# Features and router rows turned by transposing DMAs in a post-norm block with attention and eight experts

### What is the reference?

```python
def _plucker_lines(p1, p2):
    parts = [p1[..., i] * p2[..., j] - p1[..., j] * p2[..., i] for i, j in _PAIRS]
    lines = jnp.stack(parts, axis=-1)
    n = jnp.linalg.norm(lines, axis=-1, keepdims=True)
    return lines / jnp.maximum(n, 1e-12)
x_prev = jnp.pad(x[:, :-1, :], ((0, 0), (1, 0), (0, 0)))
bg = jnp.concatenate([x, x_prev], axis=-1)
q1 = (bg @ W1_q.T).reshape(B, T, H, 4)       # q2, k1, k2 likewise
q = _plucker_lines(q1, q2).transpose(0, 2, 1, 3)
k = _plucker_lines(k1, k2).transpose(0, 2, 1, 3)
logits = jnp.einsum('bhtc,bhsc->bhts', q, k @ _J6.T) * _SCALE
logits = jnp.where(causal[None, None], logits, -jnp.inf)
attn = jax.nn.softmax(logits, axis=-1)
o = jnp.einsum('bhts,bhsd->bhtd', attn, v)
...
x = _layernorm(x + _L0_attn_ref(x, ...))
logits = jnp.einsum('bsh,eh->bse', x, Wr) + rb
scores, idx = jax.lax.top_k(_sigmoid(logits), TOP_K)
out = shared + sum_e cw[..., e:e + 1] * _expert(x, Wg[e], Wu[e], Wd[e])
x = _layernorm(x + out)
```

### What was edited?

SyncE issues transposing DMAs from SBUF to SBUF in place of TensorE's transposes and the copies out of PSUM: for each batch eight of 128x512 fp16 from `feat` to `qkT` (two for each group of four heads), and four of 128x256 fp16 from `xrow` to `x1T`. They share SyncE's queue with the stores of `x1` and `x1T`. The order of heads in the point tile `p12`, and so in `feat`, becomes groups of four heads ahead of token tiles, so that one DMA finds its columns together. The filler matmuls go. Waits that were on the feature copies are replaced by waits on the DMAs or on the last other user of the PSUM bank. The diff, cut to its core:

```diff
-        p12 = sb_a("p12", [P, 2, 2, NT, H, 4])
+        p12 = sb_a("p12", [P, 2, 2, HP, NT, 4, 4])
...
+            def transpose_features(c, par):
+                sp.wait_ge(feat_done, c + 1)
+                sp.sem_inc(parted, 1)
+                for g in range(HP):
+                    for s in range(2):
+                        first = (s * HP + g) * NT * 4
+                        sp.dma_start_transpose(qkT[:, par, g, s].rearrange("p (t n) -> p t n", t=NT),
+                                               feat[:, first:first + NT * 4, :].rearrange("p k f -> p (k f)"))\
+                            .then_inc(feats_in[g], 16)
+            transpose_features(0, 0)
...
             def body(b, par, first, last):
                 if routes(b):
                     store_x1(b - 2, par)
+                    transpose_x1(b - 2, par)
                     store_x1T(b - 2, par)
+                if not last:
+                    transpose_features(b + 1, 1 - par)
 
             def store_x1(c, par):
                 sp.wait_ge(x1_done, c + 1)
                 sp.dma_start(x1_dram[bass.ds(c, 1)].rearrange("a (t p) d -> p (a t) d", p=P), x1[:, par])\
                     .then_inc(x1_out[par], 16)
 
+            def transpose_x1(c, par):
+                sp.wait_ge(split_done, c + 1)
+                sp.sem_inc(parted, 1)
+                sp.wait_ge(x1T_out[par], 16 * ((c - par) // 2) + 16)
+                sp.sem_inc(parted, 1)
+                for t in range(NT):
+                    sp.dma_start_transpose(x1T[:, par, :, t * P:(t + 1) * P],
+                                           xrow[:, par, t, 0, 0:P].bitcast(FP16)).then_inc(x1T_in[par], 16)
+
             def store_x1T(c, par):
-                sp.wait_ge(x1T_read, c + 1)
+                sp.wait_ge(x1T_in[par], 16 * NT * ((c - par) // 2 + 1))
                 sp.dma_start(x1T_dram[bass.ds(c, 1)].rearrange("a p s n -> p (a s) n"), x1T[:, par])\
                     .then_inc(x1T_out[par], 16)
...
-                    pe.wait_ge(featT_read, HP * c - 1 + half)
+                if half == 0 and not (isinstance(c, int) and c < 4):
+                    pe.wait_ge(logit_read, c - 3)
+                if half == 1 and isinstance(c, int) and 0 < c < 3:
+                    pe.wait_ge(val_read, c)
+                elif half == 1 and not (isinstance(c, int) and c == 0):
+                    pe.wait_ge(y_read, c - 2)
...
-            def transpose_feat(c, g):
-
-                w = W[(g + 1) % 2][:, :].bitcast(FP16).rearrange("p (s n) -> p s n", s=2)
-                if g == 0:
-                    pe.wait_ge(feat_done, c + 1)
-                elif g >= 2 or isinstance(c, int) and c == 0:
-                    pe.wait_ge(featT_read, HP * c + g - 1)
-                for s in range(2):
-                    for t in range(NT):
-                        first = s * NT * H + t * H + 4 * g
-                        mm = pe.transpose(w[:, s, t * P:(t + 1) * P],
-                                          feat[:, first:first + 4, :].rearrange("p h f -> p (h f)"), ident16[:, :])
-                mm.then_inc(featT_full, 1)
-
-            def stay_busy(b, par, g, times):
-
-                if not (isinstance(b, int) and b == 0):
-                    pe.wait_ge(o_read, PAIRS * b + g // 2 - 1)
-                for _ in range(times):
-                    pe.matmul(O[g // 2][:, :], ident16[:, :], qkT[:, par, g, 0, :], start=True, stop=True)
...
                     if c == 0:
-                        pe.wait_ge(featT_read, HP * b + g + 1)
+                        pe.wait_ge(feats_in[g], 32 * (b + 1))
...
-            pe.wait_ge(val_read, 1)
-            transpose_feat(0, 0)
-            transpose_feat(0, 1)
-
-            def transpose_x1(c, par, ranked, read, last=False):
-
-                pe.wait_ge(split_done, c + 1)
-
+
+            def router(c, par, ranked, read):
+
+                pe.wait_ge(x1T_in[par], 16 * NT * ((c - par) // 2 + 1))
                 pe.wait_ge(rank_read, ranked + 1)
                 pe.wait_ge(logit_read, read)
-                if not last:
-                    pe.wait_ge(outT_read, 2 * (c + 1) + 1)
-                halves = xrow[:, par, :, 0, 0:P].bitcast(FP16)
-                w = W1[:, :].bitcast(FP16).rearrange("p (s n) -> p s n", s=2)
-                for s in range(2):
-                    for t in range(NT):
-                        mm = pe.transpose(w[:, s, t * P:(t + 1) * P], halves[:, t, s * P:(s + 1) * P], ident16[:, :])
-                mm.then_inc(x1T_full, 1)
-
-            def router(c, par):
-                pe.wait_ge(x1T_read, c + 1)
                 for t in range(NT):
                     for n, (a, w) in enumerate(((0, 0), (0, 1), (1, 0))):
                         mm = pe.matmul(W1[:, t * NE:(t + 1) * NE], x1T[:, par, a, t * P:(t + 1) * P], wr_T[:, w, :],
...
                 logits(0, 0)
-                if first:
-                    transpose_feat(0, 2)
-                if not last and not first:
+                if not last:
                     project_points(b + 1, 1 - par, 0)
                 logits(0, 1)
-                if first:
-                    transpose_feat(0, 3)
-                    project_points(1, 1, 0)
                 if not last:
                     project_points(b + 1, 1 - par, 1)
...
                 logits(2, 0)
-                if routes(b):
-                    transpose_x1(b - 2, par, b - 2, b - 2)
                 logits(2, 1)
...
-                    router(b - 2, par)
+                    router(b - 2, par, b - 2, b - 2)
                 logits(3, 0)
-                if not last:
-                    stay_busy(b, par, 2, 2)
-                    if first:
-                        pe.wait_ge(val_read, 2)
-                    if routes(b):
-                        pe.wait_ge(logit_read, b - 1)
-                    transpose_feat(b + 1, 0)
                 logits(3, 1)
-                if not last:
-                    if not first:
-                        pe.wait_ge(y_read, b)
-                    transpose_feat(b + 1, 1)
                 logits(3, 2)
                 weigh(b, par, 2, (0,))
-                if not last:
-                    transpose_feat(b + 1, 2)
                 logits(3, 3)
                 weigh(b, par, 2, (1, 2, 3))
-                if not last:
-                    transpose_feat(b + 1, 3)
                 logits(3, 4)
             over_batches(pe, body)
 
...
-                act.copy(p12[:, :, :, 2 * half:2 * half + 2].rearrange("p a s t h c -> p (a s) t (h c)"),
-                         W[(half + 1) % 2][:, :].rearrange("p (t a n) -> p a t n", t=2, a=4)).then_inc(pts_read, 1)
+                act.copy(p12[:, :, :, :, 2 * half:2 * half + 2].rearrange("p a s g t j c -> p (a s g) t (j c)"),
+                         W[(half + 1) % 2][:, :].rearrange("p (t a n) -> p a t n", t=2, a=16)).then_inc(pts_read, 1)
...
-            def copy_x1T(c, par):
-                act.wait_ge(x1T_full, c + 1)
-                act.wait_ge(x1T_out[par], 16 * ((c - par) // 2) + 16)
-                act.copy(x1T[:, par].rearrange("p s n -> p (s n)"), W1[:, :].bitcast(FP16)).then_inc(x1T_read, 1)
...
-                dve.wait_ge(featT_full, HP * c)
                 if isinstance(c, int) and c == 0:
                     dve.wait_ge(feat_clear, 1)
+                else:
+                    for g in range(HP):
+                        dve.wait_ge(feats_in[g], 32 * c)
...
-            def copy_feat(c, par, g):
-                dve.wait_ge(featT_full, HP * c + g + 1)
-                dve.tensor_copy(qkT[:, par, g, :, :].rearrange("p s n -> p (s n)"),
-                                W[(g + 1) % 2][:, :].bitcast(FP16)).then_inc(featT_read, 1)
```

More of the change, by code:

```diff
@@ L197, in block_program @@
         prodB_done = sem("prodB_done"); prodB_read = sem("prodB_read")
-        feat_done = sem("feat_done"); featT_full = sem("featT_full"); featT_read = sem("featT_read")
+        feat_done = sem("feat_done"); feats_in = [sem(f"feats_in{g}") for g in range(HP)]
         s_full = sem("s_full"); s_exp = sem("s_exp"); masked = sem("masked"); pv_done = sem("pv_done")
@@ L207, in block_program @@
         xres_done = sem("xres_done"); parted = sem("parted"); pad_done = sem("pad_done"); split_done = sem("split_done"); rows_copied = sem("rows_copied")
-        x1T_full = sem("x1T_full"); x1T_read = sem("x1T_read"); x1T_out = [sem("x1T_out0"), sem("x1T_out1")]
+        x1T_in = [sem("x1T_in0"), sem("x1T_in1")]; x1T_out = [sem("x1T_out0"), sem("x1T_out1")]
         logit_full = sem("logit_full"); logit_read = sem("logit_read"); tanh_done = sem("tanh_done")
@@ L286, in products @@
             d = dst[:, :, :].rearrange("p (s h) l -> p s h l", s=2)
-            q_many, k_many = (p12[:, many, s].rearrange("p t h c -> p (t h) c") for s in range(2))
-            q_one, k_one = (p12[:, one, s].rearrange("p t h c -> p (t h) c") for s in range(2))
+            q_many, k_many = (p12[:, many, s].rearrange("p g t j c -> p (g t j) c") for s in range(2))
```

(21 more changed lines are left out.)

### What did one profiled run look like?

How to read it: one execution, slowest core, us unless ns; L and a number is a source line. 1 busy time by engine, 2 the same in 40 slices (tenths; PEclk the granted TensorE clock), 3 DMA queues, 4 the chain that set the end, 5 groups by cost and what they waited for, 6 DMA issues and landing times.

```text
span 981.4 us, 23367 instructions
## 1 busy us (share of the span) xinstructions
PE 756.0 (77%) x7440; PEld 466.4 (48%) x7440; DVE 644.7 (66%) x1648; ACT 563.9 (57%) x875; POOL 588.1 (60%) x901
## 2 busy tenths in 40 slices
PE   2799987987898898889888776966777776778710
PEld 2344533444444454445344355755665665666600
DVE  7648889779887977787775467743444343334686
ACT  1488875766777587768677533433433343444446
POOL 3456666776768777887787653044454444354466
PEclk7699998989999899899889898999889798899955
DMA  6001111201111111111011721552222222220377
GB/s 220 12 23 34 34 33 45 66 29 43 59 47 39 46 62 34 52 48 60 27 39 31 226 79 45 133 168 62 60 68 63 65 61 65 58 65 28 93 206 222
DMA packets 88796, 69.88 MB, mean 71 GB/s; under 512 B 8292, under 2 KB 77158, under 8 KB 88720
## 3 DMA queue, kind: packets, MB, share of 16 engines
q1 hardware_dynamic: 69456, 43.43, 15.5%
q0 software_dynamic: 8512, 17.06, 5.3%
q10 hardware_dynamic: 10752, 8.39, 2.9%
HBM read 38.16 MB, written 31.21 MB: 71 GB/s over the span
## 4 chain that ended last, share of the span: by engine, by line
PE 44%; DVE 16%; issue 13%; another core or an unknown queue 9%; ACT 9%; POOL 7%; DMA 1%; ACTq 0%; POOLq 0%; DVEq 0%
PE O L740 14%; PE S L916 8%; PE S L725 8%; PE O L938 4%; PE W L698 3%; POOL probs L552 3%; ACT hid L1211 3%; ACT probs L1082 3%; DVE hid L1641 2%; POOL prodB L540 2%; DVE prodA L1284 2%; DVE hid L1620 2%; PE W L764 1%; POOL rows_scratch L267 1%
## 5 line engine op out<-in xcount | busy, mean ns | idle before, releaser
L1082 ACT ACTIVATE probs<-S 128x1024 f32<-128x1024 f32 x320 | 319.8, 1044 | 151.0 <-PE S L725 127.0
L552 POOL TENSOR_SCALAR_AFFINE_SELECT probs<-probs 128x256 f32<-128x256 f32 (+1 forms) x448 | 217.9, 517 | 126.7 <-ACT probs L1082 126.3
L631 POOL DMA_INDIRECT z_scratch<-y,rows x136 | 133.5, 982 | 175.1 <-ACT y L1184 140.2
L740 PE MATMUL O<-probs,v_aug 128*32 128x512 f32 (+3 forms) x2048 | 187.6, 489 | 22.4 <-POOL probs L552 22.4
L1641 DVE TENSOR_TENSOR hid<-hid 128x512 f16<-128x512 f32 x100 | 70.8, 708 | 175.5 <-ACT hid L1211 154.0
L1192 ACT ACTIVATE silu<-S 128x512 f32<-128x512 f32 x100 | 59.9, 599 | 197.6 <-PE S L916 103.8
L938 PE MATMUL O<-w_T,hid 128*128 (+1 forms) x1200 | 104.0, 238 | 77.6 <-DVE hid L1641 65.6
L267 POOL DMA_INDIRECT rows_scratch<-xrow,slot_i x128 | 130.8, 1022 | 48.4 <-issue 29.7
L725 PE MATMUL S<-qkT 32*128 32x512 f16 (+3 forms) x1024 | 140.2, 316 | 23.0 <-ACT probs L1082 9.0
L938 PEld LDWEIGHTS O<-w_T,hid 128*128 128x128 f16 x1200 | 85.7, 107 | 101.1 <-issue 80.5
L916 PE MATMUL S<-xT_rt,w_T 128*128 128x256 f16 (+1 forms) x864 | 122.8, 294 | 11.3 <-issue 8.0
(11 more groups left out here) (158 smaller groups left out, 1063.3 us busy)
## 6 DMA issues: line engine op xcount, KB each, us to landing
rows<-rows_scratch SPq DMA_DIRECT2D x64, 130.0 KB, 2.2
z<-z_scratch SPq DMA_DIRECT2D x32, 256.0 KB, 4.2
xT<-in_x_cols ACTq DMA_DIRECT2D x16, 256.0 KB, 2.8
x_in<-in_L_attn_x ACTq DMA_DIRECT2D x16, 256.0 KB
x_scratch<-x SPq DMA_DIRECT2D x16, 256.0 KB, 2.5
x1T_scratch<-x1T SPq DMA_DIRECT2D x16, 256.0 KB, 2.1
xT_sh<-x1T_scratch SPq DMA_DIRECT2D x16, 256.0 KB
x_in<-x_scratch SPq DMA_DIRECT2D x16, 256.0 KB
```

What stands on the lines that cost most here:

```text
L552: pool.affine_select(out=v, in_=v, compare_op=ALU.is_ge, fill=0.0, base=0, pattern=[[0, v.shape[1]], [1, P]], channel_multiplier=-1).then_ ...
L631: pool.indirect_dma_start(out=z_dram, in_=y[:, q, a, :], in_offset=None, out_offset=bass.IndirectOffsetOnAxis(ap=rows[:, q, a, P + 1:P + 2 ...
L740: mm = pe.matmul(O[g // 2][32 * j:32 * j + 32, kb * P:T], value_weights(par, kb, g, j), probs[:, g % 2, c, col:col + T - kb * P], start=(g ...
L1082: act.activation(probs[:, g % 2, c, :], S[(g + c) % 2][:, :], ACT.Exp, scale=-SCALE / SPLIT_UP ** 2).then_inc(s_exp, 1)
```

### How long did it take before?

| | before |
|---|---|
| time, median of 3 runs | 984.8 us (982.04 to 990.29) |
| profiled execution, its time | 983.25 us |
| span in the profile | 981.4 us |
| TensorE matmuls busy | 756.0 us (77%) |
| VectorE busy | 644.7 us (66%) |
| ScalarE busy | 563.9 us (57%) |
| GpSimd busy | 588.1 us (60%) |
| mean granted TensorE clock | 0.883 |
| DMA traffic | 69.88 MB, mean 71 GB/s |

### What was predicted before the run?

TensorE was taken to bound the attention stage; 4.0 us less per batch over 15 batches gave up to 60 us, half counted, 15 x 2 = 30 us, hence 955 us, range 930 to 1060.

### Did it help?

The kernel now needs 1.1% more time.

The changed kernel takes 995.36 us (median of 19 runs, 985.37 to 1005.84), the one before 982.3 us in the same series (19 runs, 976.29 to 994.83). The ratio is 1.011, with a 95% interval of 1.0077 to 1.0142: slower by about 1.1%. Some executions of a kernel fall in a slower state and are left out of the ratio; it is estimated apart from the medians, whose quotient is 1.013. The execution in the profile took 996.24 us, with a span of 994.5 us and a mean granted clock of 0.854 (0.883 before).

What follows compares the result with a forecast made beforehand.

Steps and rivals of the forecast that it cites:

- What TensorE is relieved of: Attention stage, per batch: feature transposes, fillers, router's transposes and the wait for the last feature copy leave TensorE, 4.0 us.
- half of this, 2 us a batch or 30 us in all: Attention stage: of up to 60 us over 15 batches only half was counted, about 2 us a batch, 30 us.
- the forecast's 31.5 us: Attention stage: the time the prediction took for one batch before the change, about 31.5 us.
- TensorE sets the pace: Mid stage stretch of attention: TensorE busy 29.21 of 32 us, VectorE 24.56 and ScalarE 23.98, so TensorE bounds it.
- a queue that is too slow: Transposing DMAs under 40 GB/s; at 33 GB/s batches take 38 us, total near 1080 us; slower had chance 0.31.
- the lower clock: TensorE in the attention stage: matmuls at a lower clock can eat some of the gain; no size given.
- The price of the feature DMAs: Start of the next batch's scores: feature DMAs somewhat slower than plain ones (2.1 to 2.5 us), landing within about 5 us.
- the estimate of 52 us a batch: DMA queue, per batch: 40 blocks of 128x128 one after another at 1309 ns each would take 52 us.
- the queue's total: One queue, per batch: eight feature DMAs of 128 KB and four router DMAs of 64 KB, 1.25 MB in 31.5 us.

### Why was the prediction wrong?

**The main cause.** The change made the kernel 1.1% slower (995.36 against 982.3 us, ratio 1.011) because the router's rows now reach TensorE by DMA, while moving the features to DMA brought no gain to pay for it. With the router's part alone the ratio was 1.0113 (1.0071 to 1.0155; 7.4 us by the medians); with the feature DMAs alone it was 1.0021 (0.9984 to 1.0058), not clear of the time before. The traces show the cost of the router's rows in one place, where the attention stage passes into the experts. There TensorE can start the router's matmuls 7.7 us after VectorE has split the rows, in place of 2.3 us (SyncE's queue issues the four DMAs one after another for 6.3 us), and the last weighted sums and all that follows stand behind the router in TensorE's order. In every trace with these DMAs the stretch from the last batch's projections to the first division of its output is longer: 85.0 to 86.2 us against 74.0 to 76.7 us without them, and 79.5 us where fillers and the order of GpSimd's products behind VectorE's were added. In these four traces TensorE waits 3.4 to 5.5 us there for the rows, and the sums behind take 4.05 to 4.50 us at the low clock, in place of 2.35 us before. Of the 11.2 us in the changed kernel, 5.4 us are the longer way from split to router and 2.15 us the sums; the other 3.7 us weren't explained. One thing is open: with the router's part alone each batch, from the point projections of one to those of the next, also became 0.7 us shorter, and its trace reached the end of this stretch at 565.3 us against 564.7 us before. So that its loss lies in this stretch alone is not shown. DMAs for the router's rows in the batches and TensorE's transposes at the end of the stage would test it, and this was not run.

**What TensorE is relieved of was sized rightly.** The forecast took away four groups of transposes, two fillers, the router's transposes and a short wait, 4.0 us a batch. The trace has 670 matmuls fewer, just the 512 transposes of features, 128 of router's rows and 30 fillers.

**The step that failed: that half of this, 2 us a batch or 30 us in all, becomes time.** A batch took 33.28 us before and 33.23 us after; the forecast's 31.5 us for it was already low. "TensorE sets the pace" was read from its busy share, but the share holds only as long as nothing else ends last, and the transposes and fillers stood in a place where TensorE runs ahead of ScalarE. Between 100 and 520 us (some 12.6 batches) transposes and fillers of 3.65 us a batch went, about 46 us; TensorE's busy time fell by only 24.6 us (372.0 to 347.4 us), as the clock fell from 0.93 to 0.88. So about 21 us came back as slower matmuls (over the whole span the weighted sums alone went from 187.6 to 207.3 us), and the other 25 us as idle time. The forecast's range held the measured time only because it reached up to a queue that is too slow, which did not come about.

**The clock.** With the features by DMA, the router's rows on TensorE and GpSimd's products behind VectorE's, TensorE waited 0.69 and 0.53 us for exponentials between its score chunks, and the weighted sums behind ran at 1.2 GHz (granted clock 0.50): 1.94 and 2.79 us in place of 1.06 and 1.50 us. The Trainium skill's page "TensorE: Matmul & The Clock Gate" says in "What's actually happening" that "the default state is throttled, and activity releases the throttle". The trace agrees: filler matmuls in just these two waits brought the sums back to 1.06 and 1.50 us and took this kernel from 990.1 to 972.86 us (ratios to the kernel before 1.0067 and 0.9895). The prediction named the lower clock as something that can eat some of the gain and gave it no size; in the changed kernel it took back about 21 of the 46 us of TensorE's time.

**VectorE and GpSimd meet.** In the changed kernel VectorE's and GpSimd's products of the projected points run at the same time in more of the batches: VectorE's six took over 4 us in 10 of 16 batches, before in 3, and 830 ns each in place of 561 ns on average. The Trainium skill's page "SBUF — State Buffer" says in "Who interferes with whom" that the two engines share a pair of ports under an exclusive lock; that fits the 2.69 us that a product of 128x32 numbers took beside a busy GpSimd. This alone wasn't the cause: with GpSimd made to wait for VectorE's the products took 415 ns in the changed kernel and 406 ns in the one with features alone by DMA, and the time didn't fall (ratios 1.0112 and 1.0067). Fillers alone didn't help the features-only kernel either (1.002), as its waits behind VectorE grew from 25.4 to 38.1 us. Each mends one of two limits and finds the other. With both, fillers and GpSimd behind VectorE, the features-only kernel had a ratio of 0.9895 (0.9845 to 0.9945), while GpSimd behind VectorE alone gave 0.9995 in the kernel before, on another chip. That points to a freed 1% which shows once nothing takes it; but the kernel before with both was not run, so it isn't shown that the feature DMAs are what gives it. Why the two meet more often after the change is not shown; that it follows from the moved starting times is only argued.

**The price of the feature DMAs was right.** The forecast had them somewhat slower than plain ones and allowed about 5 us for the first pair. At the start of the kernel the eight DMAs are issued from 24.80 us on and the first scores run at 28.91 us, 4.1 us later; in the batches TensorE hardly waited for features. The queue issued the eight in 10.5 us, 1 MB, about 100 GB/s, above the 40 GB/s that would have made it the limit. The Trainium skill's page "VectorE: DVE Perf Modes" gives, in "The three transpose paths", 1309 ns for a 128x128 block; here 32 blocks took 10.5 us to issue, 0.33 us a block, so the estimate of 52 us a batch from that figure doesn't hold for blocks that follow each other. The rival of a queue that is too slow didn't come about: slower it was, but not by that way.

**What wasn't priced: the router's rows.** The forecast put the router's four DMAs into the queue's total and asked for the latency of the features only. It looked at one batch of the steady state, where the router's rows have slack, and not at the end of the stage, where they have none: there TensorE stood 4.83 us for them.

### What carries over to other kernels?

Before counting work taken off the busiest engine as time, look at what stands next to it in that engine's order: where the engine runs ahead of its producers, its work is exchanged for waits, and the matmuls behind such waits can run at the lower clock, as they did here behind waits of 0.69 and 0.53 us. A hand-over by DMA has to be priced at each place where the result is awaited, the ends of the stages above all, and not only in a steady batch. When two remedies each give nothing, try them together before dropping the theory: here ordering GpSimd behind VectorE gave 1.0067 alone, fillers 1.002 alone, and both 0.9895. A trace of one execution places a loss, but its span can differ from the next one's by as much as the effect under study; the ratios decide.

### What did the runs show of the hardware that was not expected?

A transposing DMA of 128x512 fp16 from SBUF to SBUF took SyncE's queue about 1.27 us to issue (median of 128, 1.19 to 2.39 us), and one of 128x256 fp16 1.24 us (median of 64), though it moves half as much: between these two sizes the time went by the instruction and not by the bytes. A VectorE instruction beside GpSimd lasted over several GpSimd instructions in a row: 2.69 us for one of 128x32 numbers (median before 0.184 us), while GpSimd's own took 0.40 to 0.63 us each. More matmuls made the kernel faster: six useless ones of 512 columns in each batch but the last took 17 us off the time of the kernel with features by DMA and GpSimd's products behind VectorE's (990.1 to 972.86 us, on two chips whose kernels before took 984.18 and 983.05 us).
